# Attention and expert layer: where the exponentials' sums over the keys are added

**Trace summary.** The page is one execution under the profiler, slowest core; times in us unless marked ns, Lnnn a source line. Parts: engine busy times, 40 slices in busy tenths (PEclk is TensorE's granted clock), DMA queues, the critical chain, the costliest instruction groups (busy, mean ns, idle before and its releaser), DMA issues.

```text
span 308.9 us, 6268 instructions
## 1 busy us (share of the span) xinstructions
PE 286.0 (93%) x2522; PEld 209.0 (68%) x2522; DVE 233.5 (76%) x374; ACT 157.2 (51%) x224; POOL 176.5 (57%) x99
## 2 busy tenths in 40 slices
PE   5768988989999899999999999979899999989995
PEld 5657666756767587676768767657686587757773
DVE  5876969999897957499695759995886767863533
ACT  2655464464655353652554255243627362857762
POOL 2307997656556463756556375355554573867772
PEclk9999999999999999999999999999999999999999
DMA  7970000000003000000000000000000000000101
GB/s 212 346 223 1 2 0 2 3 0 2 2 0 120 18 3 0 3 11 0 2 3 0 2 0 2 2 0 2 1 2 2 0 0 0 4 0 0 36 0 34
DMA packets 7500, 8.05 MB, mean 26 GB/s; under 512 B 912, under 2 KB 6432, under 8 KB 7216
## 3 DMA queue, kind: packets, MB, share of 16 engines
q1 hardware_dynamic: 7472, 7.66, 8.0%
HBM read 7.13 MB, written 0.52 MB: 25 GB/s over the span
## 4 chain that ended last, share of the span: by engine, by line
PE 49%; DVE 22%; issue 12%; POOL 5%; ACT 5%; SPq 5%; DMA 1%; POOLq 0%; DVEq 0%; ACTq 0%
PE ps L433 11%; PE ps L446 9%; PE ps L379 6%; PE ps L381 4%; PE ps L380 4%; DVE e_buf L934 4%; PE ps L481 4%; DVE rope_s L921 3%; DVE k_rot L915 3%; ACT e_buf L730 3%; PE ps L460 2%; DVE cT_all L882 2%; SPq L357 2%; PE ps L637 2%; DVE recip L938 2%
## 5 line engine op out<-in xcount | busy, mean ns | idle before, releaser
L1199 POOL TENSOR_TENSOR half_sum<-e_buf 128x1024 f32<-128x1024 f32 x32 | 79.8, 2495 | 94.8 <-DVE e_buf L934 94.7
L730 ACT ACTIVATE e_buf<-ps 128x1024 f32<-128x1024 f32 x64 | 62.1, 1022 | 85.7 <-PE ps L433 85.7
L934 DVE TENSOR_SCALAR e_buf<-e_buf 128x1024 f32<-128x1024 f32 x64 | 49.0, 781 | 35.8 <-ACT e_buf L730 35.6
L433 PE MATMUL ps<-q_sb,k_rot 32*128 32x256 f32 x1024 | 64.3, 387 | 2.7 <-ACT e_buf L730 2.7
L446 PE MATMUL ps<-e_buf,v_sb 128*64 128x256 f32 x512 | 62.1, 385 | 0.0
L433 PEld LDWEIGHTS ps<-q_sb,k_rot 32*128 32x128 f32 x1024 | 49.3, 184 | 14.3 <-issue 7.8
L1247 POOL TENSOR_TENSOR w_split<-e_buf,w_split 128x512 fp32r<-128x512 f32 x31 | 40.0, 1298 | 17.1 <-ACT w_split L833 13.5
L446 PEld LDWEIGHTS ps<-e_buf,v_sb 128*64 128x64 f32 x512 | 34.0, 136 | 20.5 <-issue 3.8
L1204 POOL TENSOR_TENSOR key_sum<-half_sum 128x1024 f32<-128x1024 f32 x16 | 38.1, 2379 | 1.3
L1134 DVE TENSOR_TENSOR e_buf<-e_buf,ps 128x512 f32<-128x512 f32 x32 | 21.4, 684 | 18.0 <-ACT e_buf L827 15.3
L827 ACT ACTIVATE e_buf<-ps,b_sb 128x512 f32<-128x512 f32 x32 | 22.0, 687 | 12.6 <-PE ps L381 12.6
(11 more groups left out here) (118 smaller groups left out, 485.1 us busy)
## 6 DMA issues: line engine op xcount, KB each, us to landing
w_ffn_raw<-w_t SPq DMA_DIRECT2D x2, 1024.0 KB, 5.3
cT_all<-ctx_in SPq DMA_DIRECT2D x1, 768.0 KB, 8.4
e_buf<-wk SPq DMA_DIRECT2D x1, 512.0 KB, 4.3
e_buf<-wq SPq DMA_DIRECT2D x1, 512.0 KB, 5.2
e_buf<-wv SPq DMA_DIRECT2D x1, 512.0 KB, 6.4
o_sb<-consts SPq DMA_DIRECT2D x1, 512.0 KB
wo_sb<-wo SPq DMA_DIRECT2D x1, 512.0 KB
x_all<-x SPq DMA_DIRECT2D x1, 384.0 KB, 9.2
```

Of the source, the lines that this page charges most:

```text
L433: ins = mm(bank(h)[:, (kt % 2) * NQ:(kt % 2 + 1) * NQ], k_rot[rows, n % 2, half, kt * P:(kt + 1) * P], q_sb[rows, n % 2, half, :], start=( ...
L730: nc.scalar.activation(e_at(n, r)[:, 2 * i:2 * i + 2, :, :].rearrange("p h k q -> p (h k q)"), flat(ps[i][:, :, :]), ACT.Exp, scale=SCALE) ...
L934: v.tensor_scalar(e, e, E_MIN, E_MAX, ALU.max, ALU.min).then_inc(clip_done, 1)
L1199: nc.gpsimd.tensor_tensor(half_sum[:, r, :, :], e[:, :, 0, :], e[:, :, 1, :], ALU.add).then_inc(half_done, 1)
```

**Starting point.**

| What | Value |
|---|---|
| time, median of 3 runs | 311.75 us (310.86 to 312.51) |
| profiled execution | 310.69 us, span 308.9 us |
| granted TensorE clock | 0.999 of full speed |
| busy: PE, DVE, ACT, POOL | 286.0, 233.5, 157.2, 176.5 us |
| POOL, two key tiles (L1199) | 32 x 2495 ns |
| POOL, two rounds (L1204) | 16 x 2379 ns, 38.1 us |
| DVE, clip (L934) | 64 x 781 ns |
| ACT, exponential (L730) | 64 x 1022 ns |
| DVE, copy of the reciprocals (L940), one at 140.62 us | 0.29 us |

**Reference program.**

```python
lat, ctx = layer_norm(latents), layer_norm(context)        # 4 x 256 x 128, 4 x 512 x 128
q, k, v = lat @ Wq, rope(ctx @ Wk), ctx @ Wv               # 16 heads of 64
attn = softmax(clip(q @ k.T * scale, -11, 11))             # over 512 keys
x = x + (attn @ v) @ Wo + bo
...
x = x + experts(layer_norm(x))                             # top 2 of 8 experts, gelu between
```

**Patch.** POOL no longer adds the two rounds of a unit. `key_sum` holds both rounds, and the ones matrix is multiplied with each of them, all added up in the same PSUM bank. `key_sum` has three buffers as before; POOL's add of two key tiles now waits for the sums of three units earlier. Some small buffers share space: `recip` lies in `rope_s`, with two waits for it, and `one2` in `max8`.

```diff
-        half_sum = sb("half_sum", [P, 2, GH, NQ])
-        key_sum = sb("key_sum", [P, 3, GH, NQ])
-        recip = sb("recip", [P, NQ])
+        key_sum = sb("key_sum", [P, 3, 2, GH, NQ])
...
-        one2 = sb("one2", [P, TT, E])
...
+        one2 = max8
+        recip = rope_s[:, 0, 0:NQ]
...
-                pe.wait_ge(ksum_done, n + 1)
-                for j in range(GH):
-                    ins = mm(bank(SUM_B)[32 * j:32 * j + 32, 0:NQ], sel_sum[:, g, :], key_sum[:, n % 3, j, :],
-                             start=(g == 0), stop=(g == G - 1))
+                pe.wait_ge(half_done, 2 * n + 2)
+                for r in range(2):
+                    for j in range(GH):
+                        ins = mm(bank(SUM_B)[32 * j:32 * j + 32, 0:NQ], sel_sum[:, g, :], key_sum[:, n % 3, r, j, :],
+                                 start=(g == 0 and r == 0), stop=(g == G - 1 and r == 1))
                 ins.then_inc(sums_done, 1)
...
             def rotate_sin(n):
                 after(dve, rope_done, n)
+                after(dve, recip_done, (n - 2) // G)
...
             def reciprocals(b):
                 dve.wait_ge(sums_done, b * G + G)
+                dve.wait_ge(rope_done, min((b + 1) * G + 2, UNITS))
...
             def add_tiles(n, r):

                 pool.wait_ge(clip_done, 4 * n + 2 * r + 2)
-                after(pool, ksum_done, n)
+                after(pool, sums_done, n - 2)
                 e = e_at(n, r)
-                nc.gpsimd.tensor_tensor(half_sum[:, r, :, :], e[:, :, 0, :], e[:, :, 1, :], ALU.add).then_inc(half_done, 1)
-
-            def add_rounds(n):
-                pool.wait_ge(half_done, 2 * n + 2)
-                after(pool, sums_done, n - 2)
-                nc.gpsimd.tensor_tensor(flat(key_sum[:, n % 3, :, :]), flat(half_sum[:, 0, :, :]),
-                                        flat(half_sum[:, 1, :, :]), ALU.add).then_inc(ksum_done, 1)
+                nc.gpsimd.tensor_tensor(key_sum[:, n % 3, r, :, :], e[:, :, 0, :], e[:, :, 1, :], ALU.add).then_inc(half_done, 1)
...
                 add_tiles(n, 0)
                 add_tiles(n, 1)
-                add_rounds(n)
```

More of the change, by code:

```diff
@@ L293, in build @@
         half_done = sem("half_done")
-        ksum_done = sem("ksum_done")
         pv_done = sem("pv_done")
```

**Estimate beforehand.** TensorE was taken to bound the kernel between units 4b+3 and 4b+4, VectorE at starts of units 4b+1 and 4b+2. +7 - 8.1 = -1.1 us, rounded to -0.5, gave 311.3 us, 8 in 10 between 307.8 and 315.0.

**Outcome.** Slower: a run takes 0.92% more time than it did.

| | before | after |
|---|---|---|
| time, median | 311.75 us (310.86 to 312.51) | 315.43 us (311.95 to 315.96) |
| profiled execution, span | 310.69 us, 308.9 us | 313.82 us, 312.0 us |
| granted TensorE clock, mean of the profiled execution | 0.999 | 0.993 |
| busy PE, DVE, POOL | 286.0, 233.5, 176.5 us | 294.7, 209.4, 137.1 us |

The ratio after to before is 1.0092 (95% interval 1.0056 to 1.0127): slower by 0.9%. The five runs of the changed kernel spread with the clock that TensorE was granted: 311.95 us at 1.000, 313.82 at 0.993, 315.43 at 0.988, 315.59 at 0.987, 315.96 at 0.982.

What follows compares the result with a forecast made beforehand.

Steps and rivals of the forecast that it cites:

- The sums' price: At three batch boundaries and in the feed-forward stage, TensorE's doubled groups of sums add 1 us each, together +7 us.
- The holds that go: At three batch boundaries, a reciprocal step and a clip freed from POOL's adds give back 2.4 us a boundary, 7.2 us.
- the forecast's sum: Over the whole kernel, sums of +7 us less 8.1 us given back: -1.1 us, rounded to -0.5.
- the first batch: In the first batch, a clip no longer held by a POOL add gives back about 0.9 us.
- The burst: POOL's key-tile adds of unit 4b+3 run together in unit 4b+4, holding other clips; total rounded from -1.1 to -0.5 us.
- The other way out: At every boundary the burst makes VectorE 1 to 2 us late for reciprocals: 315 us; slower by over 0.5% had 0.27.

**Why the prediction was wrong.**

The forecast was 311.3 us, in the main no difference; measured were 315.43 us, 0.92% slower (interval 0.56% to 1.27%), outside the range that ended at 315.0.

Attention runs in 16 units, four to a batch. The main cause of the measured outcome is a collision in unit 1 that the change brought about: POOL's adds now run beside six normalisations on VectorE that TensorE waits for. With POOL's two adds of unit 1 made to wait until VectorE had normalised the latents, and all else as changed, the kernel took 0.997 of the time of before (0.995 to 0.999), against 1.0092 with the collision. So the collision costs 1.2%, about 3.8 us (give or take 1.3, by the two intervals). It has two parts. TensorE waits 3.07 us, in place of 0.96, for the normalisations, which took 5.74 us in place of 1.67; the wait alone is worth about 2.4 us (with the wait filled by idle matmuls, behind which the clock stayed full, 313.48 us, against 311.07 us without the collision). The rest, by subtraction about 1.4 us, is the half clock that followed the wait: from the first to the second scores of unit 2 the changed kernel took 7.02 us, and 5.40 us without the collision.

TensorE's doubled sums cost 4.7 us (the kernel before with doubled sums alone: 1.0151 of its time), and POOL's missing adds gave back only 2.0 us (the changed kernel with one round's sums left out: 0.9936). Without the collision they would have given about 5.6 us (1.0151 less 0.997, of 311.5 us).

- **The sums' price: right, with luck.** The forecast was seven groups of sums, 1 us more each, all on the chain: +7 us. There are eight (the last two stand behind unit 15 and in the expert layer), 0.86 us more each, 6.9 us in all: two errors that nearly cancel. Added to the kernel before alone, 4.7 us of them show; the rest was hidden where VectorE was late anyway. In the changed kernel all of it shows: from unit 7 to 9 and from unit 11 to 13, with two groups each (1.72 us), the scores fall back by 1.95 and 1.96 us against the kernel before.
- **The holds that go: right in kind, somewhat too large.** While POOL added the two rounds, VectorE's operations stood; without these adds the reciprocal's last step fell from 2.49 to 0.48 us (0.4 was the estimate), a clip from 1.60 to 0.69 us. At each of the three batch boundaries this was to give back 2.4 us. That was read at one boundary; at the other two the last step had not been held, but the copy ahead of it (2.17 us) or normalisations were. By the starts of the scores in units 5 to 7, 9 to 11 and 13 to 15 they gave 1.95, 1.14 and 2.20 us, 5.3 in place of 7.2 us. The first batch gave 2.5 us (its scores came 3.31 us late at the second round of unit 2 and, the doubled sums taken off, 0.84 us late at unit 4). These 7.8 us less the 6.9 us of the sums make -0.9 us, and 0.997 of 311.5 us is -0.9 us too (-1.6 to -0.3): without the collision the forecast's sum, -1.1 us, would about have been met. The 5.6 us above are less than 7.8 because the sums that were hidden before, about 2.2 us, come to light when the holds go.
- **The step that failed: the first batch (units 0 to 3).** It was entered as a gift of 0.9 us, by a clip no longer held, and what POOL's next work meets when an add is taken out in front of it was put at nothing. It costs 3.8 us. Without the add of unit 0's rounds (2.39 us at 29.61 us) the adds of unit 1 began at 38.33 in place of 40.06 us, with the normalisations that TensorE needs. Before, POOL was in its own normalisations at that time and did not disturb VectorE's (1.67 us, against 1.62 us where POOL's adds waited for them). The trace of before had a sign of it: at 191.07 us four normalisations took 5.34 us beside two POOL adds.
- **The burst: right that it comes, small.** The adds of two key tiles in a batch's last unit did wait for sums of the next unit and run together in it. In unit 8 a clip stands for 1.50 us beside them, and the time from the unit's first scores to its sums grew from 11.74 to 11.97 us. The other way out, a burst that makes VectorE late for the reciprocals, at 315 us, had the right time by the wrong cause: the reciprocals still waited for TensorE's sums (0.72 us of idle VectorE in front of them).
- **The clock was left out.** The forecast took full clock throughout. One run of the changed kernel at clock 1.000 took 311.95 us, so there the low clock did not follow the wait in unit 1 (of that run no trace is kept); the others took up to 4 us more at 0.993 to 0.982. Not all of that is the collision's: the kernel before took 310.31 us at 0.999 and 312.82 us at 0.989. At full clock the collision is left with about 2 us (311.95 us against 309.73 to 310.16 without it).

The Trainium skill, "GPSIMD Engine Reference", section "Key points", says that GpSimd shares its SBUF interfaces with VectorE and contends with VectorE instructions in a 2-port mode or with two SBUF inputs. The traces agree for the reciprocal's last step, which reads two SBUF tensors (2.49 us beside a POOL add, 0.48 us without). Normalisations and clips, which read one SBUF tensor, also stood beside POOL's adds (5.74 against 1.67 us, 1.60 against 0.69 us); in which mode they ran no run here shows. "TensorE: Matmul & The Clock Gate" in the Trainium skill, Part 1, section "What's actually happening", says that a gate sets TensorE's clock by how busy it has lately been. The trace agrees here: a clock of 0.50 behind the wait of 3.07 us, and 1.00 where filler matmuls ran in it.

**What to carry to other kernels.**

Work taken from an engine off the critical path moves everything behind it on that engine forward: go through its queue, above all in the filling phase where the order is irregular, and ask what each moved operation will now run beside. Where a removal gives less than its holds were worth, compare the starts of one repeated operation in both traces; the place where the difference jumps is the place to look. A wait that lets TensorE stand can be charged twice, once as itself and once as half clock behind it.

**What the runs showed of the hardware that was not expected.**

It is not any work of POOL that holds VectorE. Six normalisations on VectorE took 1.67 us wholly inside POOL's own normalisations of one tensor (35.34 to 40.09 us), and 5.74 us beside POOL's adds of two tensors. POOL's operations differ in size too (128x128 against 128x1024), and which of the differences matters is not shown.

A wait of the same length does not always bring the low clock. In unit 0 TensorE waits 2.7 to 2.9 us for ScalarE in each of the six profiled kernels; the clock fell behind it in three of them. The stretches of the changed kernel and then of the one with POOL's adds made to wait:

```profile
22.00:24.00 2.00, 1.39 (x24) 1.33 (x28) 1.06 (x2) 0.56 (x1) 0.64 (x1) 1.00 0.00 0
24.00:26.00 2.00, 2.00 (x24) 1.66 (x17) 0.25 (x1) 1.31 (x2) 1.73 (x1) 1.00 0.00 0
```

```profile
22.00:24.00 2.00, 1.59 (x16) 1.42 (x20) 0.86 (x2) 0.36 (x1) 0.83 (x1) 0.66 0.00 0
24.00:26.00 2.00, 2.00 (x21) 1.17 (x17) 0.00 (x0) 0.00 (x0) 1.50 (x1) 0.50 0.00 0
```

The second fell to 0.50 there, the first did not. So the scores of unit 1 came 7.07 us behind those of unit 0's second round in the second kernel and 5.46 us in the first. What decides it was not tried. It is part of why the times of one kernel spread with its clock (309.73 us at 0.999 and 311.57 us at 0.994 in the kernel whose adds waited).
